# Lookups and interaction products on four shared PSUM banks, ids loaded a phase ahead, masks compared with a column in PSUM

## The chip, the cores and the metric

One core of a Trainium2 chip. The metric is the device time of the kernel in microseconds (us): the median of the runs. TensorE is called PE below, VectorE DVE, ScalarE ACT, GpSimd POOL and SyncE SP.

## What is computed

A recommendation tower for 2048 samples, all in fp32. Each sample has 26 ids; each picks a row of 128 numbers from its own table (1000 to 125000 rows). With the dense features that makes 27 vectors a sample. The 351 products of all pairs of these vectors, with the dense features twice, go through three layers.

```python
e = jnp.stack([tbl_0[ids[:, 0]], ..., tbl_25[ids[:, 25]]], axis=1)
combined = jnp.concatenate([dense_features[:, None, :], e], axis=1)
interactions = jnp.einsum('bnd,bmd->bnm', combined, combined)
z = jnp.concatenate([dense_features, interactions[:, _TRIU_I, _TRIU_J]], axis=1)
h = jnp.concatenate([z, dense_features], axis=1)
h = jnp.maximum(h @ W_top1 + b_top1, 0.0)   # 607 x 512
h = jnp.maximum(h @ W_top2 + b_top2, 0.0)   # 512 x 256
y = h @ W_top3                              # 256 x 1
```

## The kernel before

The batch is cut into 8 chunks of 256 samples, each of two tiles of 128. Three parts run on PE for each chunk.

**Vectors.** Sixteen fields are gathered: POOL issues one indirect DMA for each field of each tile (line 334), 256 in all, into a ring of 28 row buffers. PE transposes them in batches of four (`turn`, line 359) into one PSUM bank, `moved`, and ACT copies a batch into `vectors` (`keep_batch`, line 600). The other ten fields have small tables, and their rows are found by matmuls with masks (`look_up`, line 374). Two fields make a pair, and there are five pairs. A table lies in SBUF in parts of 125 rows, split into `high` (rounded to fp32r by ACT, `round_table`, line 576) and `low` (the residue, by DVE, `split`, line 515). For each part DVE makes a mask of 125 x 512 (`make_masks`, line 526): row of the part minus id, compared with the part's number. Four matmuls (two fields, high and low) use a mask. A chunk has 42 masks, 8 for each of four pairs and 10 for the last, and a ring holds 8 of them. The ids of a pair, broadcast over the partitions, are loaded by SP (line 220) into a ring of three. A pair's sum gathers in `found`, of two PSUM banks, and ACT copies it to `vectors` (`keep_pair`, line 584).

**Products.** `multiply` (line 399) forms the products of 32 samples a step, eight steps a chunk, in `gram`, of three PSUM banks. ACT copies a step out (`keep_step`, line 613). At the end of a chunk SP writes the products to scratch memory in DRAM (line 246), which is read back as `features` (line 255).

**Layers.** `first_layer` (line 418), `second_layer` (line 428) and `last_layer` (line 437) of a chunk run among the products of the next.

Each engine has its order written out by hand. `first_chunk` differs from `chunk`: it begins with the load of the ten tables (SP, line 208), which are staged in buffers that other data use later. In `chunk` PE runs the five lookups with transposes in between, then the products with the layers in between. SP's list for a chunk is: write the products of the chunk before, load ids of the pairs 3 and 4 of this chunk, load the products back, then ids, dense features and y of the neighbours. An engine takes its list in order, so a wait holds up all that stands behind it.

Of the kernel before, what the change touches and what calls it, by code (L numbers as in the profile page):

```python
# [34 lines left out]
STEP_GROUPS = 8  # L35
STEP_BANKS = 3
TILE_STEPS = TILE // QUADS // STEP_GROUPS
# [6 lines left out]
CHUNK_BATCHES = TILES * TILE_BATCHES  # L44
RING = 28

# [10 lines left out]
MASK_RING = 8  # L57
ID_RING = 3
KINDS = [ROWS[SHORT_] // PART_ROWS for SHORT_ in (ONE_HOT[0], ONE_HOT[-1])]
# [31 lines left out]
def build(nc, dense, ids, ids_of_field, tables, w1, b1, w2, b2, w3, out):  # L91
# [6 lines left out]
    with ExitStack() as ctx:  # L98
# [9 lines left out]
        identity = sb("identity", [128, 128])  # L108
        row_of_int = sb("row_of_int", [128, len(KINDS)], int32)
        row_of = sb("row_of", [128, len(KINDS)])  # L110
        ids_sb = sb("ids_sb", [TILE, ALL_TILES, FIELDS], int32)
# [34 lines left out]
        moved = ps("moved", [128, BANK])  # L146
        gram = ps("gram", [128, STEP_BANKS, BANK])
        found = ps("found", [128, 2, PAIR, CHUNK])
        mlp = ps("mlp", [128, 2, BANK])

        ids_loaded = [sem(f"ids_loaded{n}") for n in range(2)]
# [6 lines left out]
        rows_numbered = sem("rows_numbered")  # L158
        gram_cleared = sem("gram_cleared")
        high_made = sem("high_made")  # L160
# [38 lines left out]
        def _(sp):  # L199
# [76 lines left out]
            load_dense(0)  # L276
            for h in range(6, HOT):
                load_table(h)
            load_hot_ids(0, 3)
            load_hot_ids(0, 4)  # L280

# [11 lines left out]
            load_dense(1)  # L293
            load_hot_ids(1, 0)
            load_hot_ids(1, 1)
            load_hot_ids(1, 2)
# [21 lines left out]
        def _(pool):  # L318
            nc.gpsimd.memset(identity[:, :], 0.0).then_inc(constants_made, 1)
            for n, parts in enumerate(KINDS):  # L320
                nc.gpsimd.iota(row_of_int[:, n:n + 1], pattern=[[1, 1]], base=0, channel_multiplier=parts)\
                    .then_inc(constants_made, 1)
# [25 lines left out]
        def _(pe):  # L348
# [14 lines left out]
            def look_up(c, j):  # L363
                n = c * HOT_PAIRS + j
                if n >= 2:
                    pe.wait_ge(pair_kept, n - 1)
                if c == 0:
                    pe.wait_ge(low_made, PAIR * (j + 1))
                for k in range(PARTS[j]):
                    mask = c * MASKS + FIRST_MASK[j] + k  # L370
                    pe.wait_ge(mask_made, mask + 1)
                    for m in range(PAIR):
                        for part in (high, low):
                            last = nc.tensor.matmul(found[:, n % 2, m, :], part[:, part_of(j * PAIR + m, k), :],  # L374
                                                    masks[:, mask % MASK_RING, m * CHUNK:(m + 1) * CHUNK],
                                                    start=(part is high and m == 0 and k == 0),
                                                    stop=(part is low and m == PAIR - 1 and k == PARTS[j] - 1))
                    last.then_inc(mask_used, 1)

            def multiply(c, s):  # L380
                n = c * CHUNK_STEPS + s
                if n == 0:
                    pe.wait_ge(gram_cleared, 1)
                if s == 0:
                    pe.wait_ge(batch_kept, c * CHUNK_BATCHES + TILE_BATCHES)
                    pe.wait_ge(pair_kept, (c + 1) * HOT_PAIRS)
                    pe.wait_ge(dense_placed, c + 1)
                if s == TILE_STEPS:
                    pe.wait_ge(batch_kept, (c + 1) * CHUNK_BATCHES)
                if n >= STEP_BANKS:  # L390
                    pe.wait_ge(step_kept, n + 1 - STEP_BANKS)
                t, of_step = divmod(s, TILE_STEPS)
                for g in range(STEP_GROUPS):
                    at = of_tile(c * TILES + t) + (of_step * STEP_GROUPS + g) * QUADS
                    for couple in range(QUADS // COUPLE):
# [3 lines left out]
                        last = nc.tensor.matmul(gram[to:to + PRODUCT, n % STEP_BANKS, g * PRODUCT:(g + 1) * PRODUCT],  # L399
                                                two, two, start=True, stop=True, tile_position=(0, to))  # L400
                last.then_inc(step_ready, 1)
# [38 lines left out]

            def first_chunk():
                turn(0, 0)
                look_up(0, 0)
                turn(0, 1)
                look_up(0, 1)
                turn(0, 2)
                look_up(0, 2)
                turn(0, 3)
                look_up(0, 3)
                turn(1, 0)  # L450
                look_up(0, 4)
# [6 lines left out]
                multiply(0, 3)  # L458
                multiply(0, 4)
                turn(2, 0)  # L460
                multiply(0, 5)
                multiply(0, 6)
                multiply(0, 7)
                turn(2, 1)
# [46 lines left out]
        def _(dve):  # L511
# [6 lines left out]
            def make_masks(c, j):  # L518
                n = c * HOT_PAIRS + j
                dve.wait_ge(hot_ids_loaded[n % ID_RING], 16 * (n // ID_RING + 1))  # L520
                for k in range(PARTS[j]):
                    mask = c * MASKS + FIRST_MASK[j] + k
                    if mask >= MASK_RING:
                        dve.wait_ge(mask_used, mask + 1 - MASK_RING)
                    kind = KINDS.index(PARTS[j])
# [24 lines left out]
            dve.wait_ge(constants_made, CONSTANTS)  # L550
            nc.vector.tensor_copy(row_of[:, :], row_of_int[:, :]).then_inc(rows_numbered, 1)
# [20 lines left out]
        def _(act):  # L572
# [5 lines left out]
            def keep_pair(c, j):  # L578
                n = c * HOT_PAIRS + j
                if j == 0 and c >= 1:  # L580
# [3 lines left out]
                nc.scalar.activation(of_chunk(c, TILE_ROWS + j * PAIR, PAIR),  # L584
                                     found[:, n % 2, :, :].rearrange("d v (t s) -> d v t s", t=TILES), ACT.Copy)\
                    .then_inc(pair_kept, 1)
# [18 lines left out]
            def keep_step(c, s):  # L605
# [4 lines left out]
                if s == 0 and c:  # L610
# [3 lines left out]
                    products[0:PRODUCT_ROWS, ::-1, first:first + STEP_GROUPS].rearrange("p x g -> p g x"),  # L614
                    gram[0:PRODUCT_ROWS, n % STEP_BANKS, 0:STEP_GROUPS * PRODUCT]
                    .rearrange("p (g x) -> p g x", g=STEP_GROUPS),
# [32 lines left out]
            def first_chunk():  # L649
                round_table(0)  # L650
                keep_batch(0, 0)
                round_table(1)
                round_table(2)
                keep_batch(0, 1)
                round_table(3)
                keep_pair(0, 0)
                round_table(4)
                keep_batch(0, 2)
                round_table(5)
                keep_pair(0, 1)  # L660
# [12 lines left out]
                keep_step(0, 1)  # L673
                keep_step(0, 2)
                keep_batch(1, 3)
                keep_step(0, 3)
                keep_step(0, 4)
                keep_batch(2, 0)
                keep_step(0, 5)
                keep_step(0, 6)  # L680
# [96 lines left out]
```

## Time and profile before

| | |
|---|---|
| median of 3 runs | 408.83 us (408.51 to 409.34) |
| the profiled execution: time | 407.25 us |
| its span, first to last instruction | 405.4 us |
| PE, matmuls | 362.1 us busy, 89% of the span |
| POOL | 278.8 us, 69% |
| ACT | 207.8 us, 51% |
| DVE | 169.0 us, 42% |
| mean granted clock of PE | 0.970 of full speed |

The page gives busy times of the engines over the span. PEld is PE's load of the stationary operand, which overlaps the matmuls, and a matmul's duration overlaps the next one's, so that a busy PE isn't one at its peak. A share over the whole span hides that the first 81 us (the first chunk) and the rest are two different stages; the busy table by stretches and the chain in order of time tell them apart.

### The profile page before, as it was taken

How to read it: one execution, taken by the hardware profiler on the slowest of the kernel's cores; microseconds unless marked ns; L12 is line 12 of the kernel's file. 1: busy time of each engine (PE TensorE's matmuls, PEld its weight loads, DVE VectorE, ACT ScalarE, POOL GpSimd, SP SyncE). 2: the span in 40 equal slices, each digit the busy share in tenths (PEclk: the TensorE clock that was granted, in tenths of full speed). 3: DMA queues.
4: the chain of work that ended last, by engine and by line, in shares of the span. 5: the costliest groups of instructions: out<-in, count | busy, mean ns of one | idle time of the engine just before them, and what ended most of it. 6: DMA issues, size and time to landing. Idle time of an engine off the chain costs nothing.

```text
span 405.4 us, 9432 instructions
## 1 busy us (share of the span) xinstructions
PE 362.1 (89%) x4064; PEld 327.7 (81%) x4064; DVE 169.0 (42%) x365; ACT 207.8 (51%) x235; POOL 278.8 (69%) x264
## 2 busy tenths in 40 slices
PE   0366657999999999999999999999999999997986
PEld 0255557899888998899889988899889988997864
DVE  2455555178206750458017910674046801770000
ACT  2233432854574457454664457455745466447422
POOL 6788887778777777778777777777777777720000
PEclk9996868899999999999999999999999999999999
DMA  7997119156214731374117521473137411720310
GB/s 165 256 257 179 46 41 311 53 139 174 72 54 119 205 93 54 80 199 119 55 53 172 168 70 53 117 205 90 57 85 192 134 55 53 160 86 3 80 43 0
DMA packets 51176, 46.09 MB, mean 114 GB/s; under 512 B 35711, under 2 KB 40063, under 8 KB 51136
## 3 DMA queue, kind: packets, MB, share of 16 engines
q1 hardware_dynamic: 42944, 28.71, 28.2%
q0 software_dynamic: 8192, 16.79, 14.9%
q8 instruction: 32, 0.52, 0.5%
q14 instruction: 8, 0.07, 0.1%
HBM read 38.55 MB, written 6.93 MB: 112 GB/s over the span
## 4 chain that ended last, share of the span: by engine, by line
PE 88%; ACT 5%; issue 2%; DMA 2%; DVE 1%; POOL 1%; ACTq 0%
PE found L374 43%; PE mlp L418 15%; PE gram L399 14%; PE moved L359 7%; PE mlp L428 7%; ACT vectors L600 3%; PE mlp L437 2%; DMA rows<-in_tbl_dram,ids_sb 2%; ACT high L576 1%; ACT products L613 1%; POOL rows L334 1%; DVE masks L526 1%; DMA ids_sb<-in_ids_dram 0%; DVE low L515 0%; ACT hidden L645 0%
## 5 line engine op out<-in xcount | busy, mean ns | idle before, releaser
L334 POOL DMA_INDIRECT rows<-in_tbl_dram,ids_sb x256 | 277.9, 1086 | 78.9 <-issue 76.2
L374 PE MATMUL found<-masks,high 125*128 125x256 f32 x672 | 174.9, 298 | 19.9 <-DVE masks L526 19.8
L374 PE MATMUL found<-masks,low 125*128 125x256 f32 x672 | 171.0, 292 | 0.0
L526 DVE TENSOR_SCALAR masks<-hot_ids,row_of 125x512 fp32r<-125x512 int32 x336 | 148.3, 501 | 28.4 <-DMA hot_ids<-in_ids_of_field_dram 18.1
L374 PEld LDWEIGHTS found<-masks,high 125*128 125x128 f32 x672 | 135.4, 201 | 24.4 <-ACT vectors L584 15.3
L374 PEld LDWEIGHTS found<-masks,low 125*128 125x128 f32 x672 | 135.5, 202 | 0.0
L600 ACT ACTIVATE vectors<-moved 128x512 f32<-128x512 f32 x64 | 80.4, 1256 | 39.3 <-PE moved L359 39.3
L584 ACT ACTIVATE vectors<-found 128x512 f32<-128x512 f32 x40 | 48.5, 1214 | 87.5 <-PE found L374 87.5
L399 PEld LDWEIGHTS gram<-vectors 128*54 128x54 f32 x2048 | 56.8, 132 | 17.6 <-issue 15.9
L399 PE MATMUL gram<-vectors 128*54 128x54 f32 x2048 | 63.3, 218 | 5.1 <-ACT vectors L584 2.5
L613 ACT ACTIVATE products<-gram 118x432 f32<-118x432 f32 x64 | 58.7, 952 | 15.3 <-PE gram L399 15.3
L418 PE MATMUL mlp<-features,w_sb 117*128 117x256 f32 (+1 forms) x256 | 61.6, 387 | 0.8 <-ACT hidden L645 0.8
L534 DVE COPY vectors<-dense_sb 128x256 f32<-128x256 f32 x8 | 4.1, 515 | 129.0 <-PE gram L399 129.0
L418 PEld LDWEIGHTS mlp<-features,w_sb 117*128 117x128 f32 (+1 forms) x256 | 46.6, 190 | 7.7 <-DMA features<-scratch 1.3
L359 PE MATMUL moved<-identity,rows 128*128 128x128 f32 x256 | 40.0, 279 | 13.1 <-DMA rows<-in_tbl_dram,ids_sb 13.1
L359 PEld LDWEIGHTS moved<-identity,rows 128*128 128x128 f32 x256 | 29.6, 142 | 15.4 <-issue 13.1
L428 PE MATMUL mlp<-hidden,w_sb 128*128 128x256 f32 x128 | 30.8, 386 | 1.1 <-ACT hidden L626 1.1
L626 ACT ACTIVATE hidden<-mlp,b_sb 128x256 f32<-128x256 f32 x32 | 15.2, 474 | 31.3 <-PE mlp L418 31.3
L428 PEld LDWEIGHTS mlp<-hidden,w_sb 128*128 128x128 f32 x128 | 23.2, 190 | 4.9 <-ACT hidden L626 1.9
L638 ACT ACTIVATE hidden<-mlp,b_sb 128x256 f32<-128x256 f32 x16 | 7.6, 474 | 13.8 <-PE mlp L428 13.8
L546 DVE COPY features<-dense_sb 128x256 f32<-128x256 f32 x8 | 3.0, 379 | 20.9 <-PE mlp L418 20.9
L437 PE MATMUL mlp<-hidden,w_sb 128*1 128x256 f32 x32 | 8.2, 378 | 1.1 <-ACT hidden L638 1.1
(23 smaller groups left out, 36.1 us busy)
## 6 DMA issues: line engine op xcount, KB each, us to landing
hot_ids<-in_ids_of_field_dram SPq DMA_DIRECT2D x40, 256.0 KB, 4.9
scratch<-products SPq DMA_DIRECT2D x32, 169.0 KB
rows<-in_tbl_dram,ids_sb POOLq DMA_INDIRECT x256
features<-scratch SPq DMA_DIRECT2D x8, 351.0 KB
scratch<-products SPq DMA_DIRECT2D x32, 42.2 KB
dense_sb<-in_dense_dram SPq DMA_DIRECT2D x8, 128.0 KB, 3.8
vectors<-in_tbl_dram SPq DMA_DIRECT2D x2, 448.0 KB
products<-in_tbl_dram SPq DMA_DIRECT2D x2, 448.0 KB
```

The lines of the kernel that those rows point to most:

```text
L334: pool.indirect_dma_start(rows[:, (tile * TILE_ROWS + v) % RING, :], None, tables[f][:, :], bass.IndirectOffsetOnAxis(ap=ids_sb[:, tile, f ...
L359: last = nc.tensor.transpose(moved[:, m * TILE:(m + 1) * TILE], rows[:, (t * TILE_ROWS + v) % RING, :], identity[:, :])
L374: last = nc.tensor.matmul(found[:, n % 2, m, :], part[:, part_of(j * PAIR + m, k), :], masks[:, mask % MASK_RING, m * CHUNK:(m + 1) * CHUN ...
L399: last = nc.tensor.matmul(gram[to:to + PRODUCT, n % STEP_BANKS, g * PRODUCT:(g + 1) * PRODUCT], two, two, start=True, stop=True, tile_posi ...
L418: last = nc.tensor.matmul(mlp[:, m % 2, 0:CHUNK], w1_sb[0:height, k, m * 128:(m + 1) * 128], features[0:height, k, :], start=(k == 0), sto ...
L428: last = nc.tensor.matmul(mlp[:, m, 0:CHUNK], w2_sb[:, k, m * 128:(m + 1) * 128], hidden1[:, k, :], start=(k == 0), stop=(k == MTILES1 - 1))
L437: last = nc.tensor.matmul(mlp[0:1, 0, 0:CHUNK], w3_sb[:, m:m + 1], hidden2[:, m, :], start=(m == 0), stop=(m == MTILES2 - 1))
L526: nc.vector.tensor_scalar(masks[:, mask % MASK_RING, :], hot_ids[0:PART_ROWS, n % ID_RING, :], row_of[0:PART_ROWS, kind:kind + 1], float(k ...
L584: nc.scalar.activation(of_chunk(c, TILE_ROWS + j * PAIR, PAIR), found[:, n % 2, :, :].rearrange("d v (t s) -> d v t s", t=TILES), ACT.Copy)\
L600: nc.scalar.activation(vectors[:, at:at + TILE, batch[0]:batch[-1] + 1].rearrange("d s v -> d v s"), moved[:, 0:len(batch) * TILE].rearran ...
L613: nc.scalar.activation(products[0:PRODUCT_ROWS, ::-1, first:first + STEP_GROUPS].rearrange("p x g -> p g x"), gram[0:PRODUCT_ROWS, n % STE ...
L626: nc.scalar.activation(hidden1[:, m, :], mlp[:, m % 2, 0:CHUNK], ACT.Relu, bias=b1_sb[:, m:m + 1])\
```

## The change

- **Four shared banks.** `gram` (three banks) and `found` (two) become `banks` (four). Lookup j of a chunk uses bank j modulo 4, product step s bank s modulo 4. A lookup waits for the copy of the last product that was in its bank; a step from the fifth on waits for the copy four steps back. The clearing of `gram` goes.
- **Masks.** The row numbers lie in PSUM, in a bank of their own (`row_of`), one column for each part with the part's number already taken off (18 columns), and a mask is one comparison of two tensors: the ids in SBUF and the column, broadcast over 512 elements. Before, it was a tensor and a column in SBUF, with a subtraction and a comparison.
- **Ids.** The ring of ids grows from three to five, and all five pairs of a chunk are loaded during the chunk before.
- **The first chunk.** PE's list has each lookup ahead of a transpose where it was behind it, and two product steps next to each other. ACT rounds four tables before its first copy, then two tables behind each pair's copy. DVE makes the first masks ahead of the first residue. SP loads the ids of the fourth pair ahead of the tables 8 and 9.
- The ring of gathered rows grows from 28 to 32.

```diff
-RING = 28
+RING = 32
-ID_RING = 3
+ID_RING = 5
+BANKS = 4
-        gram = ps("gram", [128, STEP_BANKS, BANK])
-        found = ps("found", [128, 2, PAIR, CHUNK])
+        banks = ps("banks", [128, BANKS, BANK])
         mlp = ps("mlp", [128, 2, BANK])
+        row_of = ps("row_of", [128, BANK])
 ...
             load_dense(0)
-            for h in range(6, HOT):
-                load_table(h)
+            load_table(6)
+            load_table(7)
             load_hot_ids(0, 3)
+            load_table(8)
+            load_table(9)
             load_hot_ids(0, 4)
 ...
             def chunk(i):
                 write_products(i - 1)
-                load_hot_ids(i, 3)
-                load_hot_ids(i, 4)
                 load_pairs(i - 1)
                 load_hot_ids(i + 1, 0)
                 load_hot_ids(i + 1, 1)
                 load_dense(i + 1)
+                store_y(i - 2)
                 load_hot_ids(i + 1, 2)
-                store_y(i - 2)
+                load_hot_ids(i + 1, 3)
+                load_hot_ids(i + 1, 4)
 ...
             def look_up(c, j):
-                n = c * HOT_PAIRS + j
-                if n >= 2:
-                    pe.wait_ge(pair_kept, n - 1)
                 if c == 0:
                     pe.wait_ge(low_made, PAIR * (j + 1))
+                elif j < BANKS:
+                    pe.wait_ge(step_kept, (c - 1) * CHUNK_STEPS + max(range(j, CHUNK_STEPS, BANKS)) + 1)
+                if j >= BANKS:
+                    pe.wait_ge(pair_kept, c * HOT_PAIRS + j - BANKS + 1)
 ...
-                if n >= STEP_BANKS:
-                    pe.wait_ge(step_kept, n + 1 - STEP_BANKS)
+                if s >= BANKS:
+                    pe.wait_ge(step_kept, n + 1 - BANKS)
 ...
             def first_chunk():
+                look_up(0, 0)
                 turn(0, 0)
-                look_up(0, 0)
+                look_up(0, 1)
                 turn(0, 1)
-                look_up(0, 1)
+                look_up(0, 2)
                 turn(0, 2)
-                look_up(0, 2)
+                look_up(0, 3)
                 turn(0, 3)
-                look_up(0, 3)
                 turn(1, 0)
                 look_up(0, 4)
                 turn(1, 1)
                 multiply(0, 0)
+                multiply(0, 1)
                 turn(1, 2)
-                multiply(0, 1)
                 multiply(0, 2)
+                multiply(0, 3)
                 turn(1, 3)
 ...
-                    nc.vector.tensor_scalar(masks[:, mask % MASK_RING, :], hot_ids[0:PART_ROWS, n % ID_RING, :],
-                                            row_of[0:PART_ROWS, kind:kind + 1], float(k),
-                                            ALU.subtract, ALU.is_equal).then_inc(mask_made, 1)
+                    row = sum(KINDS[:KINDS.index(PARTS[j])]) + k
+                    nc.vector.tensor_tensor(masks[:, mask % MASK_RING, :], hot_ids[0:PART_ROWS, n % ID_RING, :],
+                                            row_of[0:PART_ROWS, row:row + 1].broadcast_to([PART_ROWS, PAIR * CHUNK]),
+                                            ALU.is_equal).then_inc(mask_made, 1)
 ...
-            nc.vector.memset(gram[0:HALF_ARRAY, :, :], 0.0).then_inc(gram_cleared, 1)
             dve.wait_ge(rows_numbered, 1)
-            for j in range(HOT_PAIRS):
+            make_masks(0, 0)
+            split(0)
+            split(1)
+            for j in range(1, HOT_PAIRS):
                 split(PAIR * j)
                 split(PAIR * j + 1)
                 make_masks(0, j)
 ...
             def first_chunk():
                 round_table(0)
-                keep_batch(0, 0)
                 round_table(1)
                 round_table(2)
-                keep_batch(0, 1)
                 round_table(3)
                 keep_pair(0, 0)
+                keep_batch(0, 0)
                 round_table(4)
-                keep_batch(0, 2)
                 round_table(5)
                 keep_pair(0, 1)
+                keep_batch(0, 1)
                 round_table(6)
-                keep_batch(0, 3)
                 round_table(7)
                 keep_pair(0, 2)
+                keep_batch(0, 2)
                 round_table(8)
-                keep_batch(1, 0)
                 round_table(9)
                 keep_pair(0, 3)
+                keep_batch(0, 3)
+                keep_batch(1, 0)
+                keep_pair(0, 4)
                 keep_batch(1, 1)
-                keep_pair(0, 4)
                 keep_step(0, 0)
+                keep_step(0, 1)
                 keep_batch(1, 2)
 ...
```

## Rows read from the trace of the kernel before

**Rows 1.** Stretches: us, PE, PEld, DVE, ACT, POOL busy; PEclk, DMA share, GB/s.
```profile
30.00:38.50 8.50, 4.63 (x28) 4.43 (x27) 4.18 (x7) 3.92 (x4) 6.98 (x6) 0.70 0.87 213
...
124.50:168.30 43.80, 43.80 (x511) 39.55 (x510) 20.07 (x45) 24.66 (x29) 33.74 (x34) 1.00 0.43 113
```

**Rows 2.** Chain in order of time, one steady chunk: start us, us, what.
```profile
167.42 4.03 PE found L374 x32
...
185.95 4.80 PE found L374 x40
190.75 1.73 PE mlp L418 x8
...
211.34 4.03 PE found L374 x32
```

**Rows 3.** The same chain in the first chunk.
```profile
18.07 6.16 PE found L374 x32
24.23 0.45 PE moved L359 x4
24.70 1.17 ACT vectors L600
25.88 0.86 ACT high L576
...
27.91 0.52 DVE masks L526
28.56 5.55 PE found L374 x32
...
66.28 0.45 PE moved L359 x4
...
80.78 3.84 PE found L374 x32
```

**Rows 4.** Waits: who waited for whom, us in total, times, longest.
```profile
PE found L374 <- DVE masks L526: 19.8, 5, 4.3
DVE masks L526 <- DMA hot_ids<-in_ids_of_field_dram: 18.1, 7, 3.6
```

**Rows 5.** SP's timeline, and issues from 10 to 13.05 us: KB, us to landing.
```profile
10.54 0.35 SPq L220 DMA_DIRECT2D hot_ids<-in_ids_of_field_dram  x1
...
12.69 0.35 SPq L230 DMA_DIRECT2D dense_sb<-in_dense_dram  x1
...
hot_ids<-in_ids_of_field_dram SPq DMA_DIRECT2D x1, 256.0 KB, 9.1
dense_sb<-in_dense_dram SPq DMA_DIRECT2D x1, 128.0 KB, 12.7
```

**Rows 6.** Timeline of DVE, first chunk: start, us, instructions, idle before.
```profile
16.30 1.23 DVE L515 TENSOR_TENSOR low<-vectors,high 125x1024 fp32r<-125x1024 f32 x1 [5.85 <-ACT high L576]
17.45 3.25 DVE L526 TENSOR_SCALAR masks<-hot_ids,row_of 125x512 fp32r<-125x512 int32 x8
...
57.24 1.49 DVE L515 TENSOR_TENSOR low<-products,high 125x1280 fp32r<-125x1280 f32 x1 [4.27 <-ACT high L576]
...
67.70 0.69 DVE L560 TENSOR_TENSOR w_sb<-w_sb,hidden 128x512 f32<-128x512 f32 x1 [4.67 <-DMA b_sb<-in_b_top_dram]
```

**Rows 7.** Timeline of ACT: the first rounding of a table.
```profile
8.03 1.06 ACT L576 ACTIVATE high<-vectors 125x1024 fp32r<-125x1024 f32 x1 [6.01 <-DMA vectors<-in_tbl_dram]
```

**Rows 8.** Timeline of DVE in the lookup phase of a steady chunk.
```profile
168.21 3.93 DVE L526 TENSOR_SCALAR masks<-hot_ids,row_of 125x512 fp32r<-125x512 int32 x8 [0.30 <-PE found L374]
172.05 0.38 DVE L546 COPY features<-dense_sb 128x256 f32<-128x256 f32 x1
```

**Rows 9.** POOL: timeline of two gathers, then the page's group of all.
```profile
9.20 0.94 POOL L334 DMA_INDIRECT rows<-in_tbl_dram,ids_sb  x1 [0.30 <-issue]
...
30.82 2.32 POOL L334 DMA_INDIRECT rows<-in_tbl_dram,ids_sb  x1 [0.30 <-issue]
...
L334 POOL DMA_INDIRECT rows<-in_tbl_dram,ids_sb x256 | 277.9, 1086 | 78.9 <-issue 76.2
```

More of the change, by code:

```diff
@@ L35 @@
 STEP_GROUPS = 8
-STEP_BANKS = 3
 TILE_STEPS = TILE // QUADS // STEP_GROUPS
@@ L108, in build @@
         identity = sb("identity", [128, 128])
-        row_of_int = sb("row_of_int", [128, len(KINDS)], int32)
-        row_of = sb("row_of", [128, len(KINDS)])
+        row_of_int = sb("row_of_int", [128, sum(KINDS)], int32)
         ids_sb = sb("ids_sb", [TILE, ALL_TILES, FIELDS], int32)
@@ L158, in build @@
         rows_numbered = sem("rows_numbered")
-        gram_cleared = sem("gram_cleared")
         high_made = sem("high_made")
@@ L293, in _ @@
             load_dense(1)
-            load_hot_ids(1, 0)
-            load_hot_ids(1, 1)
-            load_hot_ids(1, 2)
+            for j in range(HOT_PAIRS):
+                load_hot_ids(1, j)
             def chunk(i):
                 write_products(i - 1)
-                load_hot_ids(i, 3)
-                load_hot_ids(i, 4)
                 load_pairs(i - 1)
@@ L320, in _ @@
             for n, parts in enumerate(KINDS):
-                nc.gpsimd.iota(row_of_int[:, n:n + 1], pattern=[[1, 1]], base=0, channel_multiplier=parts)\
+                first = sum(KINDS[:n])
+                nc.gpsimd.iota(row_of_int[:, first:first + parts], pattern=[[1, parts]], base=0,
+                               channel_multiplier=parts)\
                     .then_inc(constants_made, 1)
@@ L373, in look_up @@
                         for part in (high, low):
-                            last = nc.tensor.matmul(found[:, n % 2, m, :], part[:, part_of(j * PAIR + m, k), :],
+                            last = nc.tensor.matmul(banks[:, j % BANKS, m * CHUNK:(m + 1) * CHUNK], part[:, part_of(j * PAIR + m, k), :],
                                                     masks[:, mask % MASK_RING, m * CHUNK:(m + 1) * CHUNK],
@@ L381, in multiply @@
                 n = c * CHUNK_STEPS + s
-                if n == 0:
-                    pe.wait_ge(gram_cleared, 1)
                 if s == 0:
@@ L398, in multiply @@
                         to = couple * HALF_ARRAY
-                        last = nc.tensor.matmul(gram[to:to + PRODUCT, n % STEP_BANKS, g * PRODUCT:(g + 1) * PRODUCT],
+                        last = nc.tensor.matmul(banks[to:to + PRODUCT, s % BANKS, g * PRODUCT:(g + 1) * PRODUCT],
                                                 two, two, start=True, stop=True, tile_position=(0, to))
@@ L453, in first_chunk @@
                 multiply(0, 0)
+                multiply(0, 1)
                 turn(1, 2)
-                multiply(0, 1)
                 multiply(0, 2)
+                multiply(0, 3)
                 turn(1, 3)
-                multiply(0, 3)
                 multiply(0, 4)
+                multiply(0, 5)
                 turn(2, 0)
-                multiply(0, 5)
                 multiply(0, 6)
@@ L550, in _ @@
             dve.wait_ge(constants_made, CONSTANTS)
-            nc.vector.tensor_copy(row_of[:, :], row_of_int[:, :]).then_inc(rows_numbered, 1)
-            nc.vector.memset(gram[0:HALF_ARRAY, :, :], 0.0).then_inc(gram_cleared, 1)
+            nc.vector.tensor_copy(row_of[:, 0:sum(KINDS)], row_of_int[:, :]).then_inc(rows_numbered, 1)
             dve.wait_ge(rows_numbered, 1)
-            for j in range(HOT_PAIRS):
+            make_masks(0, 0)
+            split(0)
+            split(1)
+            for j in range(1, HOT_PAIRS):
                 split(PAIR * j)
@@ L578, in keep_pair @@
             def keep_pair(c, j):
-                n = c * HOT_PAIRS + j
                 if j == 0 and c >= 1:
@@ L584, in keep_pair @@
                 nc.scalar.activation(of_chunk(c, TILE_ROWS + j * PAIR, PAIR),
-                                     found[:, n % 2, :, :].rearrange("d v (t s) -> d v t s", t=TILES), ACT.Copy)\
+                                     banks[:, j % BANKS, :].rearrange("d (v t s) -> d v t s", v=PAIR, t=TILES), ACT.Copy)\
                     .then_inc(pair_kept, 1)
@@ L614, in keep_step @@
                     products[0:PRODUCT_ROWS, ::-1, first:first + STEP_GROUPS].rearrange("p x g -> p g x"),
-                    gram[0:PRODUCT_ROWS, n % STEP_BANKS, 0:STEP_GROUPS * PRODUCT]
+                    banks[0:PRODUCT_ROWS, s % BANKS, 0:STEP_GROUPS * PRODUCT]
                     .rearrange("p (g x) -> p g x", g=STEP_GROUPS),
@@ L650, in first_chunk @@
                 round_table(0)
-                keep_batch(0, 0)
                 round_table(1)
                 round_table(2)
-                keep_batch(0, 1)
                 round_table(3)
                 keep_pair(0, 0)
+                keep_batch(0, 0)
                 round_table(4)
-                keep_batch(0, 2)
                 round_table(5)
                 keep_pair(0, 1)
+                keep_batch(0, 1)
                 round_table(6)
-                keep_batch(0, 3)
                 round_table(7)
                 keep_pair(0, 2)
+                keep_batch(0, 2)
                 round_table(8)
-                keep_batch(1, 0)
                 round_table(9)
                 keep_pair(0, 3)
+                keep_batch(0, 3)
+                keep_batch(1, 0)
+                keep_pair(0, 4)
                 keep_batch(1, 1)
-                keep_pair(0, 4)
                 keep_step(0, 0)
+                keep_step(0, 1)
                 keep_batch(1, 2)
-                keep_step(0, 1)
                 keep_step(0, 2)
+                keep_step(0, 3)
                 keep_batch(1, 3)
-                keep_step(0, 3)
                 keep_step(0, 4)
+                keep_step(0, 5)
                 keep_batch(2, 0)
-                keep_step(0, 5)
                 keep_step(0, 6)
```

1 line of the change is left out of this document (removed).

## The prediction

> **What bounds the kernel now.** I read the page first, then the busy table of a few stretches, the waits, the chain of work that ended last in order of time, and the timelines of SyncE (SP), VectorE (DVE), GpSimd (POOL) and ScalarE (ACT). TensorE (PE) is the busiest engine by far. In the steady part it never rests: 43.80 us of a stretch of 43.80, at full clock [rows 1]. One chunk takes 211.34 - 167.42 = 43.92 us: a lookup phase of 23.33 us up to 190.75, then the products and the layers [rows 2]. Nothing in the change takes a matmul out of that, so a steady chunk can't become shorter, only longer.
>
> The first chunk is another matter. It ends at 80.78, where the lookups of the second begin [rows 3], and the wait list puts 19.8 us of PE's idle time there, in 5 waits for masks [rows 4]. The chain shows the loop behind them: transposes of PE (24.23), their copy on ACT (24.70), only then the rounding of a table queued behind that copy (25.88), the residue on DVE, the first mask (27.91) and the next lookup (28.56). ACT's queue holds every second rounding behind a copy that needs a transpose which PE has queued behind the last lookup. One turn of that loop is 28.56 - 18.07 = 10.5 us, for about 4 us of matmuls at full clock (the ten masks of a steady pair take 4.80, so 0.48 each [rows 2]). In its pauses the clock falls too: 0.70 on average from 30 to 38.5 us [rows 1].
>
> **The first chunk, after.** ACT now rounds two tables before it waits for anything, and later two tables ahead of the lookup that uses them; PE puts each transpose behind a lookup. What is late next is either the tables' transfers or DVE, so both are worked out.
>
> Transfers: these queue in order of issue. The ids of the third pair, issued at 10.54, took 9.1 us to land (19.6); the dense tile, issued at 12.69, took 12.7 (25.4) [rows 5]. Between them lie two tables and the dense tile, 2 x 0.512 + 0.131 = 1.155 MB in 5.8 us, 199 GB/s; the DMA engines are 0.87 busy up to 38.5 [rows 1], so nothing faster is to be had. So table 3 lands some 1.3 us ahead of those ids, at 18.3, and the last one, behind 0.512 x 2 + 0.262 + 0.640 x 2 = 2.57 MB more, at 25.4 + 12.9 = 38.3. The move of the fourth pair's ids ahead of tables 8 and 9 is in that sum (0.262 MB, 1.3 us).
>
> DVE: a residue of 1024 elements takes 17.45 - 16.30 = 1.15 us from start to start, one of 1280 lasts 1.49 where that one lasts 1.23, so 1.15 + 0.26 = 1.41 [rows 6]. From table 3 on, DVE has: rounding (1.06 [rows 7]) and residue to 18.3 + 1.1 + 1.15 = 20.6, then 34 masks at r each, four residues of 1.15 and two of 1.41 (7.4 us).
>
> **The new mask** is the unknown, r, from start to start. The old one: eight in 3.25 us, 0.41 each, and 0.40 with the tail of the last taken off [rows 6]. No row of DVE reads PSUM.
> - Lower end: the compare is now an operation of two tensors. Two-tensor rows go by 1.02 ns an element (0.26 / 256), so 512 elements cost 1.15 - 0.53 = 0.62 with both inputs in SBUF.
> - Upper end: the 128x512 operation of two tensors at 67.70 lasted 0.69 in all [rows 6]; with no overlap at all between neighbours that is 0.694.
> - Value taken: the row nearest in operands is the old mask itself. It passes 512 elements at about half of 1.02 ns (0.26 us), so 0.14 of its 0.40 is fixed; with 1.02 ns an element that gives 0.526 + 0.14 = 0.666.
>
> A reason against the change stands in the Trainium skill, Perfetto Trace Analysis, section Optimizing Scalar/DVE Operations: an access of DVE costs about 60 ns in SBUF and about 125 ns in PSUM. Put onto the lower end, those 65 ns would make r 0.685, and the sum below would end at about 406 us. No row here shows it.
>
> With r = 0.666 the first chunk's last mask ends at 20.6 + 34 x 0.666 + 7.4 = 50.6; the end of a mask lies some 0.08 behind its start plus r (a residue lasts 1.23 and starts 1.15 apart), 0.13 pass from there to the matmul (27.91 + 0.52 to 28.56 [rows 3]), and four matmuls take 0.48: the lookups end at 51.3. DVE and the transfers are nearly level here: table 9 is rounded by 39.6, and DVE reaches it at 20.6 + 24 x 0.666 + 4 x 1.15 = 41.2. Without masks in the way the transfers alone would hold the end at about 48.
>
> From the end of the lookups to the second chunk passed 80.78 - 66.28 = 14.5 us [rows 3]. There the pair's copy now stands ahead of the batch's copy (1.17, as at 24.70 [rows 3]) in ACT's queue, so the first product waits for one copy fewer: 13.3. Two products in a row and the fourth bank move work about inside this stretch, where ACT's copies set the pace; I give them nothing. The second chunk begins at 51.3 + 13.3 = 64.6, which is **16.1 us earlier**. At r = 0.62 it would be 17.7, at 0.694 it would be 15.2.
>
> **The steady chunks.** Eight masks lie ready when a phase begins, the ring holds no more. The ninth was started at 168.21; all the later ones follow at r, with one copy of 0.38 among them (172.05) [rows 8]. The 42nd ends at 168.21 + 0.38 + 33 r + (r + 0.08) and reaches PE 0.13 later: 168.80 + 34 r. PE wants it at 185.95 + 9 x 0.48 = 190.27 [rows 2]. The two meet at r = 0.6315: below it PE sees nothing, above it each chunk loses 34 x (r - 0.6315). At 0.666 that is 1.2 us, and there are seven such phases: **8.2 us lost**. At 0.62 nothing, at 0.694 14.9.
>
> **Edits that I cost at nothing.** Ids a phase ahead: DVE's seven waits for ids (18.1 us [rows 4]) go, but PE didn't stall behind them, so they give no time back; they are what lets me run the masks above without a pause. SP's queue: the loads for the next chunk now wait for this chunk's masks, and behind them stands the write of the products, which can't begin before the chunk ends, 20 us after the last mask (190.75 to 211.34 [rows 2]). The load of the pairs moves ahead of two loads, and the store of y ahead of three, whose ids aren't wanted for most of a chunk. Shared banks: a lookup now waits for the copy of a product of the chunk before; the last of these, needed by the fourth pair, is done about when the first pair begins. The fifth pair waits for the first pair's copy, three lookups old. Clearing of PSUM (gone) and the 18 columns of row numbers (new) lie in DVE's pause ahead of the first residue.
>
> POOL: undisturbed, a gather takes 0.94 us and 0.30 to the next, also at 9.20 beside a residue of DVE that reads two SBUF tensors; under a row of masks one took 2.32 [rows 9]. All 256 were busy for 277.9 us, 37 over 256 x 0.94, and with the pauses between them POOL was at it for 356.8 us of the span. The old mask, with its two inputs and its output in SBUF at half the time per element, holds gathers up; a residue doesn't, and I take the new mask to be like a residue. Without the 37 us POOL's pace is 32 x 1.24 = 39.7 us a chunk against PE's 43.9, and the 40 gathers that the first chunk needs take 40 x 1.24 = 50 us, so it stays ahead of a PE that runs 16 us earlier.
>
> **The rivals.**
> - Masks fast enough (r at or under 0.63): nothing is lost later, and 16 to 18 us remain, 391 us. For it: residues overlap well. Against: no PSUM row, and the old mask has a larger fixed part.
> - Masks too slow, and the kernel **slower**: at r = 0.6945 the loss of seven phases eats the first chunk's gain, for 34 masks lie in the first chunk's path as well (272 masks x r in all). At 0.72 the gain is 14.3 and the loss 21.1, 415.6 us. For it: the input in PSUM. Against: the whole of a 512-element operation lasted 0.694.
> - POOL still held by the new masks, in proportion to their time (37 x 0.666 / 0.40 = 62 us): 25 us beyond its old end near 358, so at 383. The last chunk of before begins near 80.78 + 6 x 43.9 = 344 and takes its last rows some 27 us on, at 371 (23.3 of lookups and a few us of products), so the kernel would be some 13 us late, 422 us. Against: residues didn't lengthen the gathers beside them.
> - The change doesn't do what it says: the first chunk keeps half its pauses, through landings later than worked out or a low clock in the gaps. The gain is 8, the loss 8, about 409 us.
>
> **How the numbers follow.** The profiled execution took 407.25 us (span 405.4 and 1.85 around it); the median of the runs is 408.83, 1.58 above. The sum is 407.25 - 16.1 + 8.2 = 399.35, and against the median 400.9, my forecast, with a chance of 0.62. Fast masks (391) 0.15, slow masks (415.6) 0.12, POOL held (422) 0.03, half the gain (409) 0.08. The range goes from 390, just under r = 0.62, to 410, just over r = 0.694; it leaves out parts of the two ends and POOL. A measurement of this kernel tells about 0.2% from no change, 0.8 us. Faster: 0.62 + 0.15 and a little of the half gain, 0.79; within: 0.07; slower: 0.14.
>
> **What would show it.** First lookup of the second chunk near 64.6 (right) or above 72 (first step wrong). Masks of 0.73 us, 0.666 from start to start, in unbroken rows; PE waiting for masks in the last five of each phase, about 1.2 us a chunk, and a chunk of 45.1 us; 43.9 would mean masks under 0.63. Gathers flat near 0.94 us beside the masks; any above 2 would speak for a hold on POOL. The prediction fails most easily on r: 0.01 us there is 2.7 us of the total.

## The result, and the profile after

| | before | changed |
|---|---|---|
| median of 10 runs | 408.58 us (406.05 to 410.51) | 391.78 us (390.04 to 395.49) |
| profiled execution: time | 407.25 us | 392.02 us |
| its span | 405.4 us | 390.2 us |
| DVE busy | 169.0 us | 221.4 us |
| POOL busy | 278.8 us | 247.3 us |
| clock of PE | 0.970 | 0.996 |

The ratio is 0.960 (95% interval 0.957 to 0.964), 4.0% less, 16.8 us by the medians. The forecast was 400.9 us, 7.9 less than the median it was made against: the direction is right, the size half of what came. The time lies inside the stated range, close to the rival of fast masks (391 us).

The chain of the changed kernel in order of time (start us, us, what) shows where the second chunk begins, what its lookups wait for, and one steady chunk; these answer to [rows 3] and [rows 2]:
```profile
16.49 24.22 DMA products<-in_tbl_dram
41.14 1.27 ACT high L582
...
45.27 5.45 PE banks L380 x40
...
63.22 3.84 PE banks L380 x32
...
76.36 6.04 DMA rows<-in_tbl_dram,ids_sb
...
83.11 4.80 PE banks L380 x40
...
108.49 4.03 PE banks L380 x32
...
152.31 4.03 PE banks L380 x32
```
The second chunk begins at 63.22 us in place of 80.78, 17.6 earlier. It ends at 108.49 and so takes 45.3 us, where before it took 42.8: 2.4 of the gain are given back at once. From there a chunk takes 152.31 - 108.49 = 43.82 us, as before. 17.6 - 2.4 = 15.2 us is the whole difference of the spans (405.4 - 390.2). The transfer of the last table stands in the chain from 16.49 to the rounding at 41.14.

The busy table by stretches (us, then PE, PEld, DVE, ACT, POOL busy; PEclk, DMA share, GB/s) answers to [rows 1]:
```profile
30.00:38.50 8.50, 6.72 (x48) 6.02 (x47) 8.50 (x14) 5.88 (x6) 6.48 (x6) 1.00 1.04 226
152.31:196.13 43.82, 43.82 (x510) 39.56 (x509) 26.03 (x44) 24.73 (x28) 33.03 (x35) 1.00 0.42 115
```
In this stretch of the first chunk it is now DVE that never rests (8.50 of 8.50), the clock of PE stays at its full level, and the DMA engines are full. In a steady chunk PE has no gap, although DVE works 26.03 us of it where it worked 20.07.

The timeline of DVE answers to [rows 6] and [rows 8]:
```profile
6.04 4.87 DVE L530 TENSOR_TENSOR masks<-hot_ids,row_of 125x512 fp32r<-125x512 int32 x8 [4.17 <-DMA hot_ids<-in_ids_of_field_dram]
...
20.76 1.23 DVE L519 TENSOR_TENSOR low<-products,high 125x1024 fp32r<-125x1024 f32 x1 [2.07 <-ACT high L582]
...
42.45 1.49 DVE L519 TENSOR_TENSOR low<-products,high 125x1280 fp32r<-125x1280 f32 x1 [0.17 <-ACT high L582]
...
158.52 20.41 DVE L530 TENSOR_TENSOR masks<-hot_ids,row_of 125x512 fp32r<-125x512 int32 x34 [0.24 <-PE banks L380]
```
34 masks in one row take 20.41 us. One lasts 0.677 on average, so they start (20.41 - 0.677) / 33 = **0.598 us** apart. The prediction took 0.666. From the residue of table 3, at 20.76, DVE works on to the last mask of the first chunk with one pause, of 0.17 us, ahead of the last residue, which waits for the rounding of its table. So the landing of table 3 sets when this row of work starts, and at its end DVE and the transfers are level.

The page's groups of costliest instructions answer to the last of [rows 9] (busy us, mean ns, then idle before):
```profile
L338 POOL DMA_INDIRECT rows<-in_tbl_dram,ids_sb x256 | 246.4, 962 | 79.0 <-issue 75.9
L530 DVE TENSOR_TENSOR masks<-hot_ids,row_of 125x512 fp32r<-125x512 int32 x336 | 202.6, 677 | 8.1 <-DMA hot_ids<-in_ids_of_field_dram 4.2
```
Gathers fell from 1086 to 962 ns: of the 37 us of holds some 6 are left.

### The profile page after: what moved, and what is told of

Same layout as the page of the kernel before. It is cut to its first block, busy times and chain, and to the rows that moved or that the text cites. A ratio compares the mean times of both kernels' runs of the same rounds, so it can differ in the third digit from the quotient of the medians.

```text
span 390.2 us, 9422 instructions
## 1 busy us (share of the span) xinstructions
PE 356.6 (91%) x4064; PEld 321.7 (82%) x4064; DVE 221.4 (57%) x364; ACT 209.1 (54%) x235; POOL 247.3 (63%) x264
## 4 chain that ended last, share of the span: by engine, by line
PE 80%; DMA 8%; ACT 5%; SPq 4%; POOL 2%; issue 2%; ACTq 0%
PE banks L380 35%; PE mlp L422 15%; PE banks L403 13%; PE mlp L432 8%; PE moved L363 7%; DMA products<-in_tbl_dram 6%; SPq L209 2%; PE mlp L441 2%; POOL rows L338 2%; ACT vectors L605 2%; DMA rows<-in_tbl_dram,ids_sb 2%; ACT products L618 1%; SPq L221 1%; ACT vectors L589 1%; ACT high L582 0%
## 5 line engine op out<-in xcount | busy, mean ns | idle before, releaser
L338 POOL DMA_INDIRECT rows<-in_tbl_dram,ids_sb x256 | 246.4, 962 | 79.0 <-issue 75.9
L530 DVE TENSOR_TENSOR masks<-hot_ids,row_of 125x512 fp32r<-125x512 int32 x336 | 202.6, 677 | 8.1 <-DMA hot_ids<-in_ids_of_field_dram 4.2
L380 PE MATMUL banks<-masks,high 125*128 125x256 f32 x672 | 172.3, 296 | 18.5 <-DVE low L519 13.3
L380 PE MATMUL banks<-masks,low 125*128 125x256 f32 x672 | 167.0, 287 | 0.0
L380 PEld LDWEIGHTS banks<-masks,high 125*128 125x128 f32 x672 | 131.3, 195 | 23.2 <-issue 15.9
L380 PEld LDWEIGHTS banks<-masks,low 125*128 125x128 f32 x672 | 131.6, 196 | 0.0
L589 ACT ACTIVATE vectors<-banks 128x512 f32<-128x512 f32 x40 | 48.5, 1213 | 93.6 <-PE banks L380 93.6
L403 PEld LDWEIGHTS banks<-vectors 128*54 128x54 f32 x2048 | 55.3, 130 | 17.1 <-issue 14.2
L403 PE MATMUL banks<-vectors 128*54 128x54 f32 x2048 | 61.7, 215 | 4.7 <-ACT vectors L605 2.5
L618 ACT ACTIVATE products<-banks 118x432 f32<-118x432 f32 x64 | 58.5, 954 | 14.0 <-PE banks L403 12.9
L631 ACT ACTIVATE hidden<-mlp,b_sb 128x256 f32<-128x256 f32 x32 | 15.2, 474 | 31.2 <-PE mlp L422 31.2
## 6 DMA issues: line engine op xcount, KB each, us to landing
scratch<-products SPq DMA_DIRECT2D x32, 169.0 KB
```

Of the source, the lines that this page charges most:

```text
L338: pool.indirect_dma_start(rows[:, (tile * TILE_ROWS + v) % RING, :], None, tables[f][:, :], bass.IndirectOffsetOnAxis(ap=ids_sb[:, tile, f ...
L380: last = nc.tensor.matmul(banks[:, j % BANKS, m * CHUNK:(m + 1) * CHUNK], part[:, part_of(j * PAIR + m, k), :], masks[:, mask % MASK_RING, ...
L403: last = nc.tensor.matmul(banks[to:to + PRODUCT, s % BANKS, g * PRODUCT:(g + 1) * PRODUCT], two, two, start=True, stop=True, tile_position ...
L530: nc.vector.tensor_tensor(masks[:, mask % MASK_RING, :], hot_ids[0:PART_ROWS, n % ID_RING, :], row_of[0:PART_ROWS, row:row + 1].broadcast_ ...
L618: nc.scalar.activation(products[0:PRODUCT_ROWS, ::-1, first:first + STEP_GROUPS].rearrange("p x g -> p g x"), banks[0:PRODUCT_ROWS, s % BA ...
L631: nc.scalar.activation(hidden1[:, m, :], mlp[:, m % 2, 0:CHUNK], ACT.Relu, bias=b1_sb[:, m:m + 1])\
```

## The experiments

Two theories were on trial. One is the prediction's own, with its one number corrected: the order of the first chunk brings the gain, masks cost nothing while they start less than some 0.63 us apart, and GpSimd must be free for the gain to reach the end. The other: parts of it work by themselves (the banks, the ids, the PSUM column), or DVE's idle time hides masks of any length.

**What the mask may cost.** Each mask was cut into two operations, and then into three, which adds a fixed part each time.
```diff
+                    for first, end in ((0, 256), (256, 512)):       # or (0, 256), (256, 384), (384, 512)
+                        last = nc.vector.tensor_tensor(
+                            masks[:, mask % MASK_RING, first:end], hot_ids[0:PART_ROWS, n % ID_RING, first:end],
+                            row_of[0:PART_ROWS, row:row + 1].broadcast_to([PART_ROWS, end - first]), ALU.is_equal)
+                    last.then_inc(mask_made, 1)
```

> The changed kernel with each mask made by two operations of 256 elements, which adds one fixed part: r about 0.663, what the prediction had assumed. Its formula gives 34 x (0.663 - 0.6315) = 1.07 us late a chunk; with 2.2 us more in the first chunk and the second chunk's wait for rows shrinking by as much, 6 to 8 us in all, 398 to 400 us. If masks hide wherever VectorE has idle time, only the first chunk's 2 us show: 394 us. If every mask is on the path, 272 x 0.065 = 18 us: 409 us.

> The changed kernel with each mask made by three operations (256, 128 and 128 elements): r about 0.73. The formula gives 34 x (0.73 - 0.6315) = 3.3 us a chunk; with 4.4 us in the first chunk some 25 us in all, 415 to 418 us, slower than the kernel before. If masks hide, 396 us; if every mask is on the path, 427 us.

Two pieces: 401.07 us, ratio 0.978 (0.972 to 0.984). Three: 418.06 us, 1.019 (1.013 to 1.024), slower than the kernel before. On that chip the kernel before took 411.28, 2.7 us more than beside the changed kernel, and the first time lies 1 us above what was expected. With two pieces, the timeline of DVE in a phase and the busy table of one whole chunk:
```profile
160.28 22.60 DVE L531 TENSOR_TENSOR masks<-hot_ids,row_of 125x256 fp32r<-125x256 int32 x68
```
```profile
153.90:198.97 45.07, 45.07 (x509) 39.93 (x509) 28.65 (x86) 24.73 (x28) 34.11 (x36) 1.00 0.44 114
```
The same two views with three pieces:
```profile
168.03 24.80 DVE L531 TENSOR_TENSOR masks<-hot_ids,row_of 125x256 fp32r<-125x256 int32 x102
```
```profile
161.11:208.39 47.28, 47.28 (x509) 40.36 (x509) 31.37 (x128) 24.63 (x28) 35.92 (x38) 1.00 0.43 111
```
The first makes masks (22.60 - 0.41) / 67 x 2 = 0.662 us apart, with 0.41 us for the last operation (the prediction had used 0.666), the second 24.80 / 34 = 0.73. Above the 43.82 of the changed kernel a chunk takes 1.25 and 3.46 us longer. The prediction's formula, 34 x (r - 0.6315), gives 1.0 and 3.3. So the formula holds, with its threshold some 0.006 lower, and with the assumed r the kernel would have landed about where it was forecast. In both runs PE counts as busy through the whole chunk: the busy time grows by as much as the chunk with the same matmuls in it, so a short wait for a mask doesn't show as idle time, only in the length of the chunk.

**The column in SBUF, and the old mask.**
```diff
-        row_of = ps("row_of", [128, BANK])
+        row_of = sb("row_of", [128, sum(KINDS)])
```
The second kernel also has the old operation back (`tensor_scalar`, subtract and compare).

> The changed kernel with the same comparison of two tensors, its column in SBUF in place of PSUM. If two inputs in SBUF hold gathers as the residues do in the changed kernel's first chunk (about 0.5 us of gather for each us of residue; 0.28 under the old masks), some 58 to 104 us of holds are added, GpSimd becomes the bound and the time is 420 to 465 us. If such an operation leaves GpSimd alone, as the prediction read it from one gather, the time stays at 392 us and the masks start 0.60 to 0.62 us apart.

> The changed kernel with the old mask operation (one SBUF tensor, the column in SBUF, subtract and compare). If the new mask's worth lies in leaving GpSimd alone, gathers are held again, in all for some 37 us as before (277.9 us busy in place of 246.4), GpSimd ends near 358 us in place of 327, the last transposes wait for it and the kernel takes 396 to 399 us. If GpSimd doesn't matter, the faster masks (0.40 from start to start) leave the time at 391 us or just under.

The column in SBUF: 392.67 us, ratio 0.963 (0.959 to 0.966), not told apart from the changed kernel. The old mask: 397.68 us, 0.975 (0.972 to 0.977), on the same chip. With the column in SBUF, the page's group of gathers and the timeline of DVE:
```profile
L338 POOL DMA_INDIRECT rows<-in_tbl_dram,ids_sb x256 | 250.9, 980 | 78.8 <-issue 77.1
```
```profile
158.65 21.29 DVE L530 TENSOR_TENSOR masks<-hot_ids,row_of 125x512 fp32r<-125x512 int32 x34
```
With the old mask, the page's groups and the wait of PE for rows:
```profile
L338 POOL DMA_INDIRECT rows<-in_tbl_dram,ids_sb x256 | 269.6, 1053 | 79.1 <-issue 77.1
L530 DVE TENSOR_SCALAR masks<-hot_ids,row_of 125x512 fp32r<-125x512 int32 x336 | 159.4, 520 | 30.8 <-PE banks L380 25.8
```
```profile
PE moved L363 <- DMA rows<-in_tbl_dram,ids_sb: 7.9, 6, 2.6
```
With the old mask gathers are held for 29 us in all (269.6 - 240.6), PE waits for rows six times, and 5 to 6 us of the gain are gone (5.0 against the run with the column in SBUF, which differs from it in the mask's operation alone). So a mask that leaves GpSimd alone is worth those 5 to 6 us. The expectation's time came, but not by its path: the six waits all lie before 160 us, in the first three chunks, and none at the end, although the last gather starts at 349.3 in place of 326.1. And PSUM isn't what frees GpSimd: the comparison of two tensors with both inputs in SBUF adds only 4.5 us to the gathers, and the time stays. With the column in SBUF masks start (21.29 - 0.697) / 33 = 0.624 us apart, the prediction's lower end and just under the threshold; with the column in PSUM 0.598. The PSUM column's own gain is 0.026 us a mask, which nothing waits for.

**The order alone, and the rest alone.** The first kernel is the one before with the three new lists of `first_chunk` and nothing else; the second is the changed one with the old lists and the old order of table loads.
```diff
             def first_chunk():
+                look_up(0, 0)
                 turn(0, 0)
-                look_up(0, 0)
+                look_up(0, 1)
 ...
```

> The kernel before with the new order of the first chunk alone (lists of TensorE, ScalarE and VectorE; old masks, old banks, old ids). If the gathers' pace caps what the order can give, the second chunk begins near 62 us but the last transposes wait for rows until about 360 us: 398 to 400 us. If the order is all that matters, the whole gain comes: 390 to 392 us.

> The changed kernel with the old order of the first chunk (and of the table loads): new masks, shared banks, ids a phase ahead. If the steady phases are bound by TensorE whatever the masks cost under 0.63 us, the time is that of before, 407 to 411 us, with the pauses of the first chunk back. If the new masks, banks or ids shorten the steady part by themselves, it is under 404 us.

Order alone: 401.95 us (399.18 to 404.14), ratio 0.984 (0.979 to 0.990). The rest alone: 407.83 us, 0.999 (0.995 to 1.003), no change. Without the order nothing of the gain comes, and the order by itself keeps a little over a third of it. The list of waits of the order alone (two lines of PE), and the timelines of DVE and PE in its first chunk:
```profile
PE found L374 <- DVE masks L526: 10.7, 4, 6.7
PE moved L359 <- DMA rows<-in_tbl_dram,ids_sb: 6.7, 3, 3.9
```
```profile
38.01 3.48 DVE L526 TENSOR_SCALAR masks<-hot_ids,row_of 125x512 fp32r<-125x512 int32 x8 [5.34 <-DMA hot_ids<-in_ids_of_field_dram]
```
```profile
38.88 0.55 PE L374 MATMUL found<-masks,high 125*128 125x256 f32 x1 [6.74 <-DVE masks L526]
```
The expectation had the late rows alone, at the end of the run. They are there, 6.7 us in three waits, but in the second chunk. As much is waited in the first chunk: its fourth lookup stands for 6.74 us, because the ids of the fourth pair, which the old list of SP loads behind all ten tables, reach DVE 5.34 us late. The second chunk's lookups begin at 66.25, where the changed kernel begins them at 62.97. In the last chunk PE waits 0.6 us. So the order needs the earlier load of these ids too, which this run lacks: in a kernel that runs ahead of its gathers and ids, both come due. The four shared banks and the longer ring of rows were not tried by themselves; with the rest but the old order they bring nothing.

**Ids a phase ahead, undone.**
```diff
-ID_RING = 5
+ID_RING = 3
                 write_products(i - 1)
+                load_hot_ids(i, 3)
+                load_hot_ids(i, 4)
                 load_pairs(i - 1)
```

> The changed kernel with the old ring of three ids and the old list of SyncE for a chunk. In the kernel before, the ids of the fourth pair landed 13.4 us into a phase. With masks 0.598 us apart the last of the 18 masks behind them ends at 13.4 + 17 x 0.598 + 0.68 + 0.13 = 24.4 us, TensorE wants it at 22.85: 1.5 us late a chunk, some 9 us in all, 400 us. If the ids cost nothing either way, 392 us.

400.29 us (397.58 to 401.13), ratio 0.973 (0.967 to 0.979): 8 to 9 us of the gain go by the times (the span of the profiled execution is 399.3 in place of 390.2). The ratio, against a kernel before that was slower on that chip, shows 5. Steady chunks take 44.3 to 45.6 us in place of 43.82. The timeline of DVE shows the wait behind which the 26 later masks of a phase start:
```profile
167.37 15.63 DVE L530 TENSOR_TENSOR masks<-hot_ids,row_of 125x512 fp32r<-125x512 int32 x26 [2.31 <-DMA hot_ids<-in_ids_of_field_dram]
```
The same wait stood in the kernel before and cost nothing, because 0.40 us masks caught up with PE. Slower masks need the earlier ids.

**The new wait.** In the second chunk PE waits 2.6 us for a gather that took 6.04 to land. Just before, SP had issued three loads of ids and one of dense features, and a fourth load of ids follows while the gather is under way (timeline of SP; the three loads of the last line start at 75.69, 78.56 and 84.93, two of them behind a wait for masks):
```profile
74.27 0.90 SPq L221 DMA_DIRECT2D hot_ids<-in_ids_of_field_dram  x2
75.22 0.42 SPq L231 DMA_DIRECT2D dense_sb<-in_dense_dram  x1
75.69 9.58 SPq L221 DMA_DIRECT2D hot_ids<-in_ids_of_field_dram  x3
```
```diff
                 load_pairs(i - 1)
+                if i == 1:
+                    sp.wait_ge(mask_made, MASKS + FIRST_MASK[4])
                 load_hot_ids(i + 1, 0)
```

> The changed kernel with one more wait: in the second chunk the loads of the next chunk's ids start when the masks of the fourth pair are made (near 78 us) and not at 74. If these loads delay the gather that TensorE waits for at 82.4 us (6 us from issue to landing, where 3.3 is usual), the wait of 2.6 us falls to 0.5 or less and the time by about 2 us, to 389.5 to 390.5 us. If GpSimd's own lateness makes that wait, the time stays at 391.8 us.

390.54 us, ratio 0.951 (0.947 to 0.955) on a chip where the kernel before took 411.28. The changed kernel had not run on that chip, so both ran once more side by side, with two further steps.

> The changed kernel once more, as the measure for the three others on the same chip: 0.960 of the kernel before.

> The kernel with the next chunk's ids loaded later in the second chunk, beside the changed kernel on one chip. If the load's crowding of one gather is what costs, 1.3 to 2 us less than the changed kernel (0.956 of the kernel before).

> The same, and the ids of the later tiles and the dense tile loaded behind all tables. 0.31 MB less ahead of the last table: it lands some 1.6 us earlier and the second chunk begins near 61.7 us in place of 63.2. If the transfers set the first chunk's end but the gathers' pace sets the next wait, TensorE waits for rows in the second chunk by as much as was won, and the time is that of the kernel with later ids; if nothing else is late, 1.5 us less.

> The same, and in the second chunk the transpose that waits for rows stands behind the last lookup. If the gathers' pace is the next wait, moving it 5 us on gives the first chunk's 1.5 us through: 388 to 389.5 us. If the first chunk's start didn't move, no change against the kernel with later ids.

```diff
-            load_ids(1, slice(TILES, ALL_TILES))
 ...
-            load_dense(0)
 ...
             load_hot_ids(0, 4)
+            load_ids(1, slice(TILES, ALL_TILES))
+            load_dense(0)
```

| six runs each, one chip | median | lowest to highest | ratio to before, 95% interval |
|---|---|---|---|
| changed kernel | 391.71 | 390.06 to 393.17 | 0.961 (0.957 to 0.965) |
| ids later | 390.10 | 388.58 to 390.80 | 0.957 (0.953 to 0.961) |
| and tables first | 388.89 | 388.14 to 390.55 | 0.955 (0.951 to 0.959) |
| and the transpose later | 388.90 | 387.78 to 389.15 | 0.954 (0.950 to 0.958) |

The intervals overlap, and part of their width comes from the kernel before, against which all four are measured; the medians step down by 1.6 and 1.2 us and then stay. The second step is no larger than the spread of six runs (2.2 to 2.4 us), so it rests on the trace. With the ids later, in the first of the two runs (390.54 us), the same gather, the 56th, lands in 3.59 us, and PE's wait for rows falls from 2.6 to 0.5 (the chain, and the list of waits):
```profile
76.90 3.59 DMA rows<-in_tbl_dram,ids_sb
```
```profile
PE moved L365 <- DMA rows<-in_tbl_dram,ids_sb: 0.5, 1, 0.5
```
In the second run PE's list has no wait for rows, where the changed kernel beside it waits 1.6 us. With the tables first the rounding of the last table starts at 38.75 in place of 41.14 (timeline of ACT), the residue of table 3, from which DVE works without a pause, at 19.12 in place of 20.76 (timeline of DVE), the same gather lands in 2.60 us (the chain), and the span is 386.3 us:
```profile
38.75 1.28 ACT L584 ACTIVATE high<-products 125x1280 fp32r<-125x1280 f32 x1 [1.72 <-DMA products<-in_tbl_dram]
```
```profile
19.12 1.23 DVE L521 TENSOR_TENSOR low<-products,high 125x1024 fp32r<-125x1024 f32 x1 [1.59 <-ACT high L584]
```
```profile
75.75 2.60 DMA rows<-in_tbl_dram,ids_sb
```
The expectation allowed for the gathers' pace taking this back. It didn't: PE waits for no rows, and the last step, which moves the transpose, has nothing left to win. The version with ids later and tables first beats both kernels: 388.9 us.

## Why the prediction was right and wrong

- **PE bounds the steady chunks, and nothing there gets shorter**: right. 43.82 us a chunk, and the rest without the order gives 0.999.
- **The first chunk loses its loop and the second begins 16.1 us earlier**: right in mechanism, 17.6 measured. By the prediction's own terms the masks that came (34 x 0.068 us shorter) would have made it 18.4. The transfers were later than worked out, which took 1.5 of that: the residue of table 3 began at 20.76 and not at 20.6 - 1.15 = 19.45, and the last table, rounded at 41.14 where 38.3 was its landing in the sum, held DVE up by another 0.17. The stretch behind the lookups took 63.22 - 50.72 = 12.5 us where 13.3 was forecast.
- **The new mask at 0.666 us**: this is the step that failed. It measured 0.598, below the lower bound of 0.62, which came from operations with both inputs in SBUF. The choice between the bounds went by the old mask's fixed part of 0.14; the new one has (0.598 - 0.526) = 0.07. The two pieces a mask show that part by itself: one more operation costs 0.662 - 0.598 = 0.064 us. An operation of another kind brought its own fixed part with it. The term that hung on it, 8.2 us lost in seven phases, is zero. The lower bound was worked out a little low as well: 512 elements at 1.02 ns are 0.52 us and not 0.53, so it should have been 0.63, at the threshold itself; the column in SBUF measured 0.624.
- **The threshold of 0.63 and its slope**: right, shown by two and three pieces a mask. The rival of fast masks named this case and its 391 us, and gave it a chance of 0.15 against 0.62. That its time came within 1 us is in part luck: more was won in the first chunk than the prediction's 16.1, and 2.4 us were lost to a wait that it did not have. In spans the forecast was 399.35 - 1.85 = 397.5; 8.2 less for the masks, 1.5 less for the first chunk and 2.4 more for the wait make 390.2, which is the span measured.
- **The rule on PSUM** (the Trainium skill, Perfetto Trace Analysis, Optimizing Scalar/DVE Operations: about 60 ns of access in SBUF, about 125 in PSUM): the trace doesn't agree. Masks with the column in PSUM start 0.026 us closer together than with the column in SBUF. By the rule the sum would have been 406 us; the measurement decides.
- **GpSimd isn't held by the new masks**: right, 962 ns a gather. **It stays ahead of PE**: wrong in one chunk. The count of gathers was right, but the time to land was left out: 6.04 us beside three to four loads of ids and one of dense features, which cost 2.4 us. Starting those loads later took most of the wait away in one run and all of it in the other. The row that the prediction took for a hold by masks alone, 2.32 us at 30.82 [rows 9], lies beside a residue as well, as the last section shows.
- **Ids a phase ahead cost nothing and give nothing back, but let the masks run without a pause**: right for the masks, and worth 5 to 9 us with them. They do cost something: beside the gather of the second chunk, the loads are what made PE wait.

## What to carry to other kernels

When an edit makes one engine's operation slower to relieve another, work out from the trace the start-to-start time at which it begins to matter, here 0.63 us a mask: that threshold was good to 0.006 us, while the price itself was a guess between rows of other operations. Where such a price decides the sum and no row has it, the cases on both sides of the threshold deserve nearly even chances, not a middle value. And when a kernel runs ahead of where it ran, look again at all that was early by a margin: gathers, ids, and what is issued together with them.

## What the runs showed that was not expected

A two-tensor operation of DVE with one input broadcast from PSUM starts every 0.598 us for 512 elements, against 0.624 with both inputs in SBUF.

The gathers that are still long in the changed kernel are six between 18 and 45 us, of 1.34 to 2.02 us, and each begins while a residue is running (two inputs of 1024 or 1280 elements in SBUF). The timelines of POOL and DVE have two of them, with the residues:
```profile
34.02 1.76 POOL L338 DMA_INDIRECT rows<-in_tbl_dram,ids_sb  x1 [0.30 <-issue]
...
41.07 2.02 POOL L338 DMA_INDIRECT rows<-in_tbl_dram,ids_sb  x1 [0.30 <-issue]
```
```profile
33.74 1.21 DVE L519 TENSOR_TENSOR low<-features,high 125x1024 fp32r<-125x1024 f32 x1
...
40.79 1.48 DVE L519 TENSOR_TENSOR low<-vectors,high 125x1280 fp32r<-125x1280 f32 x1
```
The residues end at 34.95 and 42.27, and the gathers at 35.78 and 43.09, 0.83 and 0.82 us later. All six end 0.81 to 0.83 us after the residue that ran when they began, while the gathers at 16.92 and 10.61, during which a residue started, took 0.95 and 0.94. So a residue does hold GpSimd up, if it is running when the gather begins. The prediction had read the contrary from one gather, at 9.20, which began within 0.01 us of its residue (at 9.19 in the timeline of DVE). Its gather of 2.32 us at 30.82 ends at 33.14, again 0.83 after a residue:
```profile
31.10 1.21 DVE L515 TENSOR_TENSOR low<-w_sb,high 125x1024 fp32r<-125x1024 f32 x1
```
The old masks hold gathers too (1053 ns on average, against 980 with the other operation and the same column), but by less than that row seems to say: beside masks alone, at 29.23, one took 1.28. Why residues do and masks with both inputs in SBUF hardly do wasn't tried.
